# Expert results scattered to token order by slot, in groups of seven DMAs, instead of gathered by token

## The diff under test

Rows of `xe` get two more elements, the token's number and its first expert (POOL writes them into each chunk ahead of its scatter); rows of `ye` get one, the row of a new array `yt` to which the result belongs. The output phase gathers nothing: POOL loads 896 consecutive rows of one expert from `ye`, copies their row numbers into an index tile, and scatters the rows to `yt` in seven indirect DMAs; 18 rounds of the 8 experts, each from its first used slot. SyncE loads a chunk of both results from `yt` with one DMA as soon as the rounds that it needs have landed. `yt` is set to zero during the expert phase. The ring of output tiles has two instead of four.

```diff
+GROUP = 7 * 128
+FILL_ROUNDS = 16
@@ class Scatter
+    def number(self, pool, n):
+        g, ch = divmod(n, NCHK)
+        i = n % self.RING
+        pool.tensor_scalar(self.chunk[i][:, :, C], self.ids[:, ch * CHK:(ch + 1) * CHK], float(g * 128 * KT), None, ALU.add)
+        pool.tensor_scalar(self.chunk[i][:, :, C + 1], self.first_expert[:, n * CHK:(n + 1) * CHK], 0.0, None, ALU.add
+                           ).then_inc(self.numbered, 1)
@@ Scatter.put
         pool.wait_ge(self.chunk_in[i], (turn + 1) * 16)
+        if n + 1 < self.chunks:
+            self.number(pool, n + 1)
+        pool.wait_ge(self.numbered, n + 2)
@@
+class Results:
+    RING = 3
...
+    def load(self, pool, q):
+        at = pool.value_load(self.starts[0:1, q:q + 1], min_val=0, max_val=E * (self.cap + GROUP) - GROUP)
+        pool.dma_start(self.rows[q % self.RING][:], self.ye[bass.ds(at, GROUP), :].rearrange("(p k) c -> p k c", k=CHK)
+                       ).then_inc(self.rows_here[q % self.RING], 16)
+
+    def turn_index(self, pool, q):
+        padded = 16 * E if q % self.RING == 0 else 0
+        pool.wait_ge(self.rows_here[q % self.RING], padded + 16 * (q // self.RING + 1))
+        pool.tensor_copy(self.index[q % self.RING][:], self.rows[q % self.RING][:, :, C]).then_inc(self.index_here, 1)
+
+    def landed(self, pool, q):
+        i = q % self.RING
+        pool.wait_ge(self.result_out[i], 16 * CHK * (q // self.RING + 1))
+        if q % E == E - 1:
+            pool.sem_inc(self.rounds_out, 1)
+
+    def put(self, pool, q, limit, q_end):
+        if q >= 2:
+            self.landed(pool, q - 2)
+        if q + 1 < q_end:
+            self.load(pool, q + 1)
+        pool.wait_ge(self.index_here, q + 2)
+        for j in range(CHK):
+            pool.indirect_dma_start(
+                out=self.yt[:, :],
+                out_offset=bass.IndirectOffsetOnAxis(ap=self.index[q % self.RING][:, j:j + 1], axis=0),
+                in_=self.rows[q % self.RING][:, j, 0:C], in_offset=None,
+                bounds_check=limit, oob_is_err=False).then_inc(self.result_out[q % self.RING], 16)
+        if q + 1 < q_end:
+            self.turn_index(pool, q + 1)
@@ expert_phase, SyncE and VectorE
-                    sp.wait_ge(turned, t - RING + 1)
+                    sp.wait_ge(out_ready, t - RING + 1)
+            def fill(e, q):
+                at = q * s["FIRST"] + e * per_turn
+                sp.dma_start(y_tok[bass.ds(at, per_turn), :].rearrange("(p a r) c -> p a (r c)", p=FP, r=4),
+                             zeros[:].unsqueeze(1).to_broadcast([FP, per_turn // (4 * FP), 4 * C])).then_inc(filled, 16)
...
-                dve.tensor_copy(rows_out[e % RING][0:TM, :, :], back_ps[0:TM, :, :]).then_inc(out_ready, 1)
+                dve.tensor_scalar(second[0:TM, :], rows_in[e % RING][0:TM, :, C + 1], float(e), float(s["T"]),
+                                  ALU.not_equal, ALU.mult).then_inc(second_set, 1)
+                dve.wait_ge(second_set, t + 1)
+                dve.tensor_tensor(rows_out[e % RING][0:TM, :, C], rows_in[e % RING][0:TM, :, C], second[0:TM, :], ALU.add)
+                dve.tensor_copy(rows_out[e % RING][0:TM, :, 0:C], back_ps[0:TM, :, :]).then_inc(out_ready, 1)
@@ output_phase
-    OUTS = 4
+    OUTS = 2
+            def load_y(g, ch, first):
+                if not first:
+                    sp.wait_ge(z_ready, (g - 1) * NCHK + ch + 1)
+                elif ch == NCHK - 1:
+                    sp.wait_ge(const_turned, 10)
+                sp.wait_ge(results.rounds_out, sp.value_load(needed[0:1, bass.ds(g * NCHK + ch, 1)], min_val=1,
+                                                             max_val=s["ROUNDS"]))
+                sp.dma_start(y_pair[ch], yt_v[bass.ds(g, 1), :, :, ch * CC:(ch + 1) * CC].rearrange("g p c d -> (g p) c d")
+                             ).then_inc(y_in[ch], 16)
...
-            for g in range(PR):
-                pair(g, g == 0)
+            last_row = pool.to_reg(results.last)
+            results.load(pool, 0)
+            results.turn_index(pool, 0)
+            for q in range(results.groups):
+                results.put(pool, q, last_row, results.groups)
+            for q in range(results.groups - 2, results.groups):
+                results.landed(pool, q)
```

More of the change, by code:

```diff
@@ L31 @@
 LULL = 3000
+ROW = C + 2
+YROW = C + 1
+NOWHERE = 1.0e9
+GROUP = 7 * 128
+FILL_ROUNDS = 16
 def plan(n_images):
@@ L41, in plan @@
     assert tm * tiles * BLOCKS == cap and tm <= 128
-    return dict(N=n_images, T=tokens, CAP=cap, PR=pairs, J=pairs * KT, TM=tm, TILES=tiles, DROP=E * cap)
+    rounds = -(-cap // GROUP)
+    first_row = E * CHK * 2 * 14 * 8
+    assert first_row * FILL_ROUNDS == 2 * tokens
+    return dict(ROUNDS=rounds, FIRST=first_row, N=n_images, T=tokens, CAP=cap, PR=pairs, J=pairs * KT, TM=tm, TILES=tiles, DROP=E * cap)
 class Steps:
@@ L142, in conv_norm_phase @@
         std_ready, rstd_ready, hat_ready = sem("std_ready"), sem("rstd_ready"), sem("hat_ready")
-        logits_scaled, logits_done = sem("logits_scaled"), sem("logits_done")
+        logits_scaled = sem("logits_scaled")
         xn_out = [sem(f"xn_out{q}") for q in range(SETS)]
@@ L408, in __init__ @@
         self.chunks = s["PR"] * NCHK
-        self.chunk = [sb(f"chunk{i}", [128, CHK * C]) for i in range(self.RING)]
+        self.tokens = s["T"]
+        self.chunk = [sb(f"chunk{i}", [128, CHK, ROW]) for i in range(self.RING)]
+        self.ids = sb("ids", [128, KT])
+        self.first_expert = sb("first_expert", [128, s["J"]], BF16)
+        self.numbered = sem("numbered")
+        self.first_row = s["FIRST"]
         self.chunk_in = [sem(f"chunk_in{i}") for i in range(self.RING)]
@@ L417, in load @@
         i = n % self.RING
-        pool.dma_start(self.chunk[i][:], self.xn[g * 128:(g + 1) * 128, ch * CHK * C:(ch + 1) * CHK * C]
-                       ).then_inc(self.chunk_in[i], 16)
+        pool.dma_start(self.chunk[i][:, :, 0:C], self.xn[g * 128:(g + 1) * 128, ch * CHK * C:(ch + 1) * CHK * C]
+                       .rearrange("p (j c) -> p j c", j=CHK)).then_inc(self.chunk_in[i], 16)
     def landed(self, pool, n):
@@ L437, in put @@
                     out_offset=bass.IndirectOffsetOnAxis(ap=self.slots[:, c, n * CHK + j:n * CHK + j + 1], axis=0),
-                    in_=self.chunk[i][:, j * C:(j + 1) * C], in_offset=None,
+                    in_=self.chunk[i][:, j, :], in_offset=None,
                     bounds_check=limit, oob_is_err=False).then_inc(self.scattered[i], 16)
@@ L441, in put, with __init__, pad @@
             self.landed(pool, n - 1)
-def route_phase(nc, s, logits, xe, slots, gates, needed, scatter):
+class Results:
+    RING = 3
+    def __init__(self, nc, ctx, s, ye, yt):
+        sb = lambda name, shape, dt=F32: ctx.enter_context(nc.sbuf_tensor(name, shape, dt))
+        sem = lambda name: ctx.enter_context(nc.semaphore(name))
+        self.ye, self.yt, self.cap, self.groups = ye, yt, s["CAP"], s["ROUNDS"] * E
+        self.last = s["FIRST"] + 2 * s["T"] - 1
+        self.starts = sb("starts", [128, self.groups], U32)
+        self.rows = [sb(f"result{i}", [128, CHK, YROW]) for i in range(self.RING)]
+        self.index = [sb(f"result_index{i}", [128, CHK], U32) for i in range(self.RING)]
+        self.rows_here = [sem(f"rows_here{i}") for i in range(self.RING)]
+        self.index_here = sem("index_here")
+        self.result_out = [sem(f"result_out{i}") for i in range(self.RING)]
+        self.rounds_out = sem("rounds_out")
+    def pad(self, pool):
+        pool.memset(self.rows[0][:], NOWHERE).then_inc(self.index_here, 1)
+        pool.wait_ge(self.index_here, 1)
+        for e in range(E):
+            at = e * (self.cap + GROUP) + self.cap
+            pool.dma_start(self.ye[at:at + GROUP, :].rearrange("(p k) c -> p k c", k=CHK), self.rows[0][:]
+                           ).then_inc(self.rows_here[0], 16)
+    def load(self, pool, q):
[25 more added lines that the diff above has]
+            self.turn_index(pool, q + 1)
@@ L449, in route_phase @@
+def route_phase(nc, s, logits, xe, slots, gates, needed, needed_out_rounds, scatter, results):
     PR, J, CAP, DROP, TILES = s["PR"], s["J"], s["CAP"], s["DROP"], s["TILES"]
@@ L464, in route_phase @@
         junk = sb("junk", [128, E, J], BF16)
-        zeros = sb("zeros", [ZP, 4 * C])
+        zeros = sb("zeros", [ZP, 4, ROW])
         top = [sb(f"top{c}", [128, J]) for c in range(2)]
         first, rel = (sb(n, [128, J]) for n in ("first", "rel"))
+        rounds_needed = rel[:, 0:GR]
+        most = first[:, 6 * (GR - 1):6 * (GR - 1) + GR]
         ones, below, one_row = sb("ones_r", [128, 128]), sb("below", [128, 128]), sb("one_row", [128, 1])
@@ L477, in route_phase @@
         expert_base, spare, picks = sb("expert_base", [128, E]), sb("spare", [128, E]), sb("picks", [128, E])
+        slot_zero, starts = sb("slot_zero", [128, E]), results.starts
         tile_rows, tile_end = sb("tile_rows", [128, 1]), sb("tile_end", [128, 1])
```

(98 more changed lines are left out.)

## The program it belongs to

```python
logits = xf @ Wg + bg                                   # T = 100352 tokens, C = 128
topv, topi = jax.lax.top_k(logits, K)                   # K = 2 of E = 8
wts = jax.nn.softmax(topv, axis=-1)
order = jnp.argsort(-wts[:, 0])
...
cap = int(CAP_RATIO * T / E)                            # 15680
keep = pos < cap
slot = jnp.where(keep, tiF * cap + pos, E * cap)
buf = jnp.zeros((E * cap + 1, C), xf.dtype).at[slot].set(xrep)
h = jax.nn.gelu(jnp.einsum('ecd,edf->ecf', eb, W1) + b1[:, None, :], approximate=False)
y = jnp.einsum('ecf,efd->ecd', h, W2) + b2[:, None, :]
gate = jnp.where(keep, wo.reshape(-1), 0.0)
contrib = yf[slot] * gate[:, None]
...
return input + x_skip + moe_out                         # moe_out scaled by layer_scale
# then: out = x * a_w * a_h, 3x3 convolution, batch norm, out * sigmoid(out)
```

## Where the time went without the edit

| | before |
|---|---|
| median of 3 runs | 6,765.02 us |
| profiled execution: time, span | 6,791.17 us, 6,789.3 us |
| PE busy, whole span | 5,126.7 us (76%) |
| DVE busy | 2,395.9 us (35%) |
| ACT busy | 1,505.1 us (22%) |
| POOL busy | 3,470.4 us (51%) |
| output, 4,400 to 5,000 us: PE, DVE, POOL busy | 448.1, 298.6, 364.0 us of 600 |
| output, 5,600 to 6,200 us: PE, DVE, POOL busy | 432.2, 291.5, 370.1 us of 600 |
| experts, 2,600 to 3,200 us: PE, DVE, POOL busy | 487.5, 122.4, 478.1 us of 600 |
| experts after the last scatter, 3,880 to 4,080 us: PE busy | 200.0 us of 200 |
| chain that ended last: PE, unknown releaser, issue, DVE, POOL | 14%, 12%, 6%, 4%, 2% |

### Profiler output for the unedited kernel

The page is one execution under the profiler, slowest core; times in us unless marked ns, Lnnn a source line. Parts: engine busy times, 40 slices in busy tenths (PEclk is TensorE's granted clock), DMA queues, the critical chain, the costliest instruction groups (busy, mean ns, idle before and its releaser), DMA issues. The chain is left out here.

```text
span 6789.3 us, 66184 instructions
## 1 busy us (share of the span) xinstructions
PE 5126.7 (76%) x20680; PEld 2808.4 (41%) x20680; DVE 2395.9 (35%) x4770; ACT 1505.1 (22%) x3688; POOL 3470.4 (51%) x3393
## 2 busy tenths in 40 slices
PE   9999995107777878878778993677777777777777
PEld 4555575104444444444444552233333333333333
DVE  0012248951112211212112224344444454454443
ACT  2233354502222222222222331001110010101001
POOL 0000000077777777777776005665666666566561
PEclk9999997558899989889888996788888888888888
DMA  8877789713333322222222223222222222222210
GB/s 170 184 187 194 194 212 282 262 50 118 95 99 96 95 78 82 83 79 81 81 80 60 67 68 111 80 83 84 88 85 76 69 74 69 69 80 84 68 44 28
DMA packets 840396, 711.25 MB, mean 105 GB/s; under 512 B 596072, under 2 KB 681710, under 8 KB 836090
## 3 DMA queue, kind: packets, MB, share of 16 engines
q1 hardware_dynamic: 666362, 466.30, 25.1%
q0 software_dynamic: 109312, 139.69, 7.7%
q10 hardware_dynamic: 64512, 102.79, 4.4%
HBM read 440.11 MB, written 385.75 MB: 122 GB/s over the span
## 5 line engine op out<-in xcount | busy, mean ns | idle before, releaser
L1106 POOL DMA_INDIRECT y_ring<-ye,slots x1568 | 1579.9, 1008 | 942.4 <-issue 940.7
L1139 PE MATMUL cp<-padded,taps_o 128*128 128x448 f32 x4032 | 1740.7, 585 | 345.9 <-issue 174.0
L435 POOL DMA_INDIRECT xe<-chunk,slots x1568 | 1543.4, 984 | 477.4 <-issue 477.4
L877 PE MATMUL hid_ps<-xt,w_sb 128*128 128x448 f32 x2240 | 1062.3, 625 | 395.5 <-DVE xt L942 389.1
L1139 PEld LDWEIGHTS cp<-padded,taps_o 128*128 128x128 f32 x4032 | 811.8, 206 | 1175.8 <-issue 1028.1
L923 ACT ACTIVATE hid<-hid_ps,b_cols 128x448 f32<-128x448 f32 x1120 | 700.6, 634 | 1846.8 <-PE hid_ps L877 1100.5
L885 PE MATMUL y_ps<-hid,w_sb 128*128 128x448 f32 x2240 | 905.1, 547 | 36.5 <-DVE yt L948 36.4
L877 PEld LDWEIGHTS hid_ps<-xt,w_sb 128*128 128x128 f32 x2240 | 470.2, 221 | 819.1 <-issue 707.5
L942 DVE COPY xt<-xt_ps 128x448 f32<-128x448 f32 x280 | 174.8, 624 | 1394.2 <-remote 810.2
L1205 ACT ACTIVATE outb<-cp,shift,s 128x448 f32<-128x448 f32 x224 | 162.3, 725 | 2252.5 <-remote 1019.0
L515 POOL MEMSET zeros<- 98x512 f32 x1 | 0.5, 526 | 1109.8 <-POOLq L107 1109.8
(11 more groups left out here) (195 smaller groups left out, 3496.6 us busy)
## 6 DMA issues: line engine op xcount, KB each, us to landing
xe<-zeros SPq DMA_DIRECT2D x16, 3920.0 KB
rows_in<-xe SPq DMA_DIRECT2D x280, 224.0 KB
ye<-rows_out SPq DMA_DIRECT2D x280, 224.0 KB
xin<-in_x_dram SPq DMA_DIRECT2D x256, 196.0 KB
conv<-rows ACTq DMA_DIRECT2D x256, 196.0 KB
pix<-conv SPq DMA_DIRECT2D x224, 224.0 KB, 5.0
xn<-hat SPq DMA_DIRECT2D x112, 448.0 KB, 4.3
chunk<-xn POOLq DMA_DIRECT2D x112, 448.0 KB
```

The costliest lines, as they stand in the source:

```text
L435: pool.indirect_dma_start(out=self.xe[:, :], out_offset=bass.IndirectOffsetOnAxis(ap=self.slots[:, c, n * CHK + j:n * CHK + j + 1], axis=0 ...
L877: pe.matmul(hid_ps[f][:, 0:NT], w1_sb[e][:, f * 128:(f + 1) * 128], xt[e % 2][:], start=True, stop=True).then_inc(hid_done, 1)
L1106: pool.indirect_dma_start(out=y[ch][c][:, j * C:(j + 1) * C], out_offset=None, in_=ye[:, :], in_offset=bass.IndirectOffsetOnAxis(ap=slots[ ...
L1139: last = pe.matmul(cp[i % 2][:, 0:HB * W], taps[:, t, :], padded[b][:, img, hb * HB + kh:hb * HB + kh + HB, kw:kw + W], start=(t == 0), st ...
```

## On the chip

Slower: a run takes 4.4% more time than it did.

The kernel after takes 7,078.82 us (median of 10 runs, 7,033.46 to 7,103.87) against 6,781.05 us before (median of 10, 6,751.53 to 6,793.77): ratio 1.0438, 95% interval 1.0408 to 1.0468. It is slower by 4.4%.

What follows compares the result with a forecast made beforehand. The prediction took VectorE, TensorE and POOL as one chain bounding the output phase, about 160 us per image pair. Savings of 280 us less costs of 145 us gave 6,640 us, between 6,460 and 6,880 us.

Steps and rivals of the forecast that it cites:

- 280 us less: Output phase: summed savings, 100 us on ten pairs while POOL works and 180 us on the last six.
- 145 more: Summed costs: 60 us for the first chunk's later start, 60 us in the expert phase, 25 us for routing.
- VectorE is held up by POOL's streams of indirect DMAs: Output and expert phases: VectorE's waits without releaser, 17.7 us each in the output phase, were read as holding by POOL's streams.
- Shorter streams save about 10 us on each of ten pairs while POOL works: Output phase during POOL's scatters: groups of seven instead of streams of fourteen gathers were to save 100 us.
- Only the first chunk waits for results, 60 us: Output phase start: first chunk waits about 110 us for scatter groups, where the first four chunks needed 74; 60 us later.
- POOL is done after about 1,600 us, and the last pairs then save 30 us each: Output phase: 144 groups at 11 us end before the phase does; the last six pairs save 180 us.
- The stages ahead of the output phase cost 85 us: Expert phase 60 us (chunk numbering, two small VectorE operations per tile, 100 MB of zeros), routing 25 us.
- The rival: short pauses do not let VectorE go, about 6,880 us: Output phase: without the memset no pair gains while POOL works; expert phase loses 150 us; slower in general had 0.29.

## Afterwards

### Why the prediction was wrong

The forecast was 6,640 us (6,460 to 6,880; its terms, 280 us less and 145 more than 6,765, add up to 6,630); measured were 7,078.82 us. Two things went wrong, and each of them alone takes all of the gain or nearly all. POOL's stream of indirect DMAs held the other engines back: 574 of the 4,032 convolution matmuls ran in its 1,413 us, and that made the kernel slower. And 71 of the 112 chunks needed the last of the 18 rounds of results, so that even with free engines most of the convolution had to wait for the end of the stream.

| output phase | engines held by the stream | engines free (three clears per group) |
|---|---|---|
| chunks wait for their rounds | 7,079 us (before 6,781): the kernel after | 6,935 us (before 6,637) |
| chunks wait for the first round only | 7,052 us (before 6,812) | 6,116 us (before 6,812) |

The 6,935, 7,052 and 6,116 us are single runs; the two lower ones leave the experts' results out of the sums. Taking away one cause leaves the kernel 3.5 to 4.5% slower than before; taking away both makes it 10% faster. From the first result DMA to the end the four traces take 2,916, 2,842, 2,855 and 1,892 us, the kernel before 2,664. The held engines alone make the kernel slower (7,052 us against 6,812). The wait for the rounds was not measured alone: the run that frees the engines has by its clears a stream of 1,667 us instead of 1,413, and most of its loss is that; what the wait costs at 1,413 us is the estimate in 3.

1. *VectorE is held up by POOL's streams of indirect DMAs.* Right in kind, and it goes further: TensorE is held too, its weight loads coming 1.4 to 2.1 us apart instead of 0.38 without waiting for data, and ScalarE, which read a finished bank 59.9 us late in the median of the stream and 0.04 us late behind it. It is the indirect DMAs and not the traffic: with plain DMAs of the same rows to consecutive addresses, which leave the results out of the sums, the kernel took 6,179.05 us (before 6,637.35), at 258 GB/s in the stream.

2. *Shorter streams save about 10 us on each of ten pairs while POOL works.* This step failed. I took a group of seven for a short stream, with some 2 us between two; the pause was 1.03 us in the median and did not end the stream. The engines were held almost continuously: 574 of 4,032 convolution matmuls in 1,413 us, 2.3 pairs, where ten were to run. With 2.7 us between groups (three clears, 6,935.40 us) or 3.4 us (waiting for the landing, 7,116.01 us) that holding is gone.

3. *Only the first chunk waits for results, 60 us.* This step failed as well, and by itself would have taken most of the gain. I priced the first of the 18 rounds, rightly enough (VectorE began on the first chunk 86 us behind the first result DMA; the forecast had 110), and took later chunks to find their results waiting. With the engines free, the loads come two or three per round, the first 41 chunks with 17 rounds, and the other 71 all need the eighteenth. So 2,718 of the 4,032 convolution matmuls can only run behind the stream, whatever its length: in the three runs with a longer pause 1,314 had run by its end (1,667, 1,801 and 1,914 us), and the rest took 1,175 to 1,186 us. For the kernel after that puts a floor under the output phase, by estimate 1,413 + 1,175 = 2,588 us, against 2,664 before: 76 us less, where the stages ahead of it cost 52 more, so that nearly all the gain is gone before any engine is held. The holding adds the rest: 1,503 instead of 1,175 us behind the stream, 328 us. That rounds and chunks run apart like this lies in the routing, as working the reference's router through on its own inputs shows: 66,901 of the 200,704 choices fall on one expert, 58,792 of the 100,352 tokens have a softmax weight of exactly 1, and equal weights keep token order. So that expert's 15,680 places fill with early tokens, some 360 from each of the first 42 chunks and few from any later one; spread over all 112 chunks it would be 140.

4. *POOL is done after about 1,600 us, and the last pairs then save 30 us each.* Right in kind, too small in size: the stream took 1,413 us, and a pair takes 110 us once POOL is quiet, 50 us less than the 160 before.

5. *The stages ahead of the output phase cost 85 us.* Measured in the two traces: 52 us to the first result DMA.

6. *The rival: short pauses do not let VectorE go, about 6,880 us.* It named the first of the two causes, but supposed that no pair gains while POOL works; the pairs lose, 585 us a pair between 5,000 and 5,600 us instead of 160.

### What to carry to other kernels

When work is turned round from the reader's order to the producer's (results scattered by slot instead of gathered by token), work out how many units of the new order each reader needs before pricing the saved instructions: here 71 of 112 chunks needed all 18 rounds, so with the engines free the phase became the stream plus 1,175 to 1,186 us. A long run of indirect DMAs was here a cost for every engine, not for POOL alone: try pauses in it (2.7 us behind every seven were enough), and look for the effect in the issue gaps of an engine that waits for nothing. And where two causes each take nearly the whole gain, runs that remove one of them show no gain; cross them before a theory is dropped.

### What the runs showed of the hardware

A stream of indirect DMAs from POOL slowed the issue of TensorE, whose weight loads came 1.4 to 2.1 us apart instead of 0.38 though they use neither POOL's tiles nor its queue, and of ScalarE. POOL kept its pace (median 0.977 us for each of the 1,008 scatters). A page of the Trainium skill, "SBUF — State Buffer" (section "SBUF: two separate sides"), has VectorE and GpSimd share a pair of ports under an exclusive lock. As TensorE and ScalarE slowed too, a lock between VectorE and GpSimd cannot be the whole of it; which resource it is stays open.

Instruction fetch is an obvious suspect for steps of 0.70 us. Between 4,905 and 4,925 us, in which TensorE falls into these steps, the trace of the kernel after has packets of two data queues only:

```profile
q0 software_dynamic: 623, 1.79, 28.0%
q10 hardware_dynamic: 144, 0.23, 3.1%
```

(Packets, MB, share of the 16 engines.) The Trainium skill, "Runtime: NRT & Kernel Launch" (section "Instruction fetch mechanics"), describes instructions streamed in pages over a DMA queue of the sequencer. None of these was on its way then, which speaks against it; no run tested it.

The turn is narrow: with 1.03 us between groups of seven (median) the engines are held, with 2.7 us they go as freely as with 4.4 us. The length of a group matters as well. In the expert phase of the kernel before, streams of fourteen lie 3.4 us apart (median), and VectorE still sits idle in them, for 9.1 us at a stretch (median of the longest idle stretches in 95 streams), against 2.6 us at most between 3,890 and 4,080 us, behind the last scatter; groups of seven 3.4 us apart, with POOL waiting for their landing, do not hold it. One of those streams of fourteen begins here:

```profile
2619.20 1.00 POOL L435 DMA_INDIRECT xe<-chunk,slots  x1 [0.30 <-issue]
```

Its last DMA ends at 2,636.83 us. VectorE works until 2,628.93 us, 9.7 us into the stream, and again from 2,639.22 us, 2.4 us behind its end. A group of seven is over after 8.8 us, and that a pause must outlast these 2.4 us would fit all the runs; no run was made to test it. The age of the stream alone does not decide: 86 us into that of the kernel after, following 69 us of idleness, VectorE and TensorE took the first chunk at full pace (seven transposes in 1.73 us). What is used up in between, and comes back in a pause, stays open.
